# Attention outputs kept as channels by queries, and other turns written as column-tiled products with the unit matrix

### Which function is being tuned?

```python
h1 = _ln(x, n1_g, n1_b)
x = _attn(h1, h1, q1, k1, v1, o1_w, o1_b, 20) + x          # self
h2 = _ln(x, n2_g, n2_b)
x = _attn(h2, context, q2, k2, v2, o2_w, o2_b, 20) + x     # cross
h3 = _ln(x, n3_g, n3_b)
a, g = jnp.split(h3 @ ff_w1 + ff_b1, 2, axis=-1)
x = a * gelu(g) @ ff_w2 + ff_b2 + x
# second block, on the new x
hs = _mha(x @ Wq, enc @ Wk, enc @ Wv)                      # text
ca_hs1 = _mha((ca.T @ Wq_ca)[indices], x, x)               # cam
ca_hs2 = _mha(ca_hs1 @ Wq, ca @ Wk_ca, ca @ Wv_ca)
out = (hs + ca_hs2) @ Wout + b_out + x

def _attn(x, ctx, wq, wk, wv, wo, bo, heads):
    sim = jnp.einsum('bhid,bhjd->bhij', q, k) * scale
    out = jnp.einsum('bhij,bhjd->bhid', softmax(sim), v)
    return out.transpose(0, 2, 1, 3).reshape(b, n, heads * dh) @ wo + bo
```

### Which lines change?

In self and cross, the sums of the exponentials are spread over their channels by a product of a selection matrix (`pick_sum`) with `o_sb`, which stays channels by queries; VectorE takes the reciprocal of the whole 128 x 512 bank in place and multiplies `o_sb` by it. `out` takes `o_sb` as it is, so `outT` and the copy to `oT` fall away, and the output weights are loaded into the rows of that layout in 40 small transfers. The remaining turns of 32-bit data by `turn` and of the context are products with the unit matrix, 32 columns at a time. Some places of the plan are moved, and the wait for the biases is split off.

```diff
...
-    "outT": 6.5,
-    "out": 9.2,
+    "out": 7.2,
     "lnT1": 15.5,
     "q": 19.8,
-    "outTc": 6.5,
-    "outc": 8.7,
+    "outc": 7.4,
...
-    "cam2_4": 23.7,
+    "cam2_4": 22.2,
...
+    "NM_dve_0": 1.0,
+    "MT_pe_0": 1.4,
+    "MT_act_0": 2,
+    "MD_sp_0": 2.2,
...
-    "mx_step_2": 1,
+    "mx_step_2": 0.5,
...
+        for i, (n, g) in enumerate((n, g) for n in ("o1", "o2") for g in range(5)):
+            self.sp.append((AT["weights_o"] + AT["weights_o_by"] * i, ("weights_o", n, g)))
...
     def after_self(self, b, end):
-        self.plain(end + AT["outT"], "outT", "self", b)
...
-        o_tok = ring("o_tok", 2, [128, TT, D])
+
+        o_tok = [w_kctx[:, :].rearrange("p (t d) -> p t d", t=TT), sb("o_tok", [128, TT, D])[:, :, :]]
+
+        pick_sum = sb("pick_sum", [128, 2, 128])
...
-                        for n in ("o1", "o2", "Wout"):
-                            sp.dma_start(wide[n][0:HALF, :, :], w[n].rearrange("(c p) n -> p c n", c=2)).then_inc(w_rest, 16)
+                        sp.dma_start(wide["Wout"][0:HALF, :, :], w["Wout"].rearrange("(c p) n -> p c n", c=2)).then_inc(w_rest, 16)
...
+                elif name == "weights_o":
+
+                    n, g = args
+                    sp.wait_ge(cleared, max(CLEARED_NO[w_o] for w_o in ("o1", "o2")))
+                    half, place = SELF.o_place[g]
+                    for k in range(GH):
+                        sp.dma_start(wide[n][HW * k + 9 * place:HW * k + 9 * place + 8, half, :], w[n][8 * (GH * g + k):8 * (GH * g + k) + 8, :])\
+                            .then_inc(w_rest, 16)
...
+            def turn_cols(to, src, unit):
+
+                for j in range(0, src.shape[1], 32):
+                    last = nc.tensor.matmul(to[j:min(j + 32, src.shape[1]), :], src[:, j:min(j + 32, src.shape[1])], unit, start=True, stop=True)
+                return last
+
             def turn(bank, src, n_tiles, rows):
 
                 for t in range(n_tiles):
@@ -894,7 +923,7 @@
                         to = bank[0:HALF if last_one else 128, c * 256 + t * 128:c * 256 + t * 128 + rows]
                         flat = src[0:rows, :, :].rearrange("p t d -> p (t d)")
                         first = t * D + c * HALF
-                        last = nc.tensor.transpose(to, flat[:, first:first + (HALF if last_one else 128)], ident[0:rows, 0:rows])
+                        last = turn_cols(to, flat[:, first:first + (HALF if last_one else 128)], ident[0:rows, 0:rows])
...
-                        last = nc.tensor.transpose(bank[0:size, t * 128:(t + 1) * 128], flat[:, t * CD:t * CD + size], ident[:, :])
+                        last = turn_cols(bank[0:size, t * 128:(t + 1) * 128], flat[:, t * CD:t * CD + size], ident[:, :])
...
-                elif name == "outT":
-                    f_name, b = args
-                    bank = bank_for(*step)
-                    pe.wait_ge(*emptied_at("EVT", plan.turn_no[args]))
-                    turn(bank, o_tok[0 if f_name == "self" else 1], TT, 128)
                 elif name == "out":
                     k, b = args
                     all_weights()
                     bank = bank_for(*step)
-                    before = ("outT", ("self", "cross")[k], b)
-                    pe.wait_ge(*emptied_at(*before))
-                    project_tok(bank, oT[oT_no[before] % 2], wide[("o1", "o2")[k]])
+                    turn_w = plan.turn_no[("self", "cross")[k], b]
+                    pe.wait_ge(*emptied_at("EVT", turn_w))
+                    project_tok(bank, o_sb[turn_w % 2][:, :].rearrange("p (c t) -> p c t", c=2), wide[("o1", "o2")[k]])
...
                     pe.wait_ge(o_read, turn_w + 1)
+                    if f.dh == 8:
+                        pe.wait_ge(ident_ready, 1)
+                        for half in range(2):
+                            last = project(bank[:, half * N:(half + 1) * N], pick_sum[:, half, :], o_sb[turn_w % 2][:, half * N:(half + 1) * N],
+                                           start=True, stop=True)
+                        last.then_inc(misc_full, 1)
+                        continue
...
+                    by_tile = ident[:, :].rearrange("p (k r) -> p k r", k=GH)
+                    for half in range(2):
+                        n = sum(1 for place in SELF.o_place if place[0] == half)
+                        to = pick_sum[:, half, :].rearrange("p (k r) -> p k r", k=GH)
+                        nc.vector.tensor_copy(to[:, :, 0:9 * n].rearrange("p k (s c) -> p k s c", c=9),
+                                              by_tile[:, :, 0:9 * n].rearrange("p k (s c) -> p k s c", c=9)[:, :, :, 8:9].broadcast_to([128, GH, n, 9]))
+                        nc.vector.tensor_copy(to[:, :, 9 * n:HW], by_tile[:, :, 8:9].broadcast_to([128, GH, HW - 9 * n]))
...
-                    to = o_cam if f is CAM else o_tok[0 if f is SELF else 1 if f is CROSS else b % 2]
-                    view = bank[0:f.n_q, 0:nqt * 256].rearrange("p (t e k c) -> p t e k c", t=nqt, e=2, c=HW)
+                    to = o_cam if f is CAM else o_tok[b % 2]
                     over = recip[turn_w % 2]
                     if f.dh == 8:
-                        sets = [(e, sum(1 for place in f.o_place if place[0] == e)) for e in range(2)]
-                        for e, n in sets:
-                            by_set = view[:, :, e, :, 0:9 * n].rearrange("p t k (s c) -> p t k s c", c=9)
-                            last = nc.vector.reciprocal(over[:, :, 12 * e:12 * e + GH * n].rearrange("p t (k s) -> p t k s", s=n), by_set[:, :, :, :, 8])
-                        link(last)
-                        for t in range(nqt):
-                            for e, n in sets:
-                                by_set = view[:, t, e, :, 0:9 * n].rearrange("p k (s c) -> p k s c", c=9)
-                                heads = to[:, t, 96 * e:96 * e + GH * 8 * n].rearrange("p (s k c) -> p k s c", k=GH, c=8)
-                                factor = over[:, t, 12 * e:12 * e + GH * n].rearrange("p (k s) -> p k s", s=n)
-                                last = nc.vector.tensor_tensor(heads, by_set[:, :, :, 0:8], factor.unsqueeze(3).broadcast_to([128, GH, n, 8]), ALU.mult)
-                        last.then_inc(emptied["D"], 1)
+                        link(nc.vector.reciprocal(bank[:, :], bank[:, :]))
+                        nc.vector.tensor_tensor(o_sb[turn_w % 2][:, :], o_sb[turn_w % 2][:, :], bank[:, :], ALU.mult).then_inc(emptied["D"], 1)
...
-                        pool.wait_ge(w_rest, 16 * N_REST)
+                        pool.wait_ge(w_bias, 16 * N_BIAS)
...
```

More of the change, by code:

```diff
@@ L177 @@
     "rows_act": -27,
+    "NM_dve_0": 1.0,
+    "MT_pe_0": 1.4,
+    "MT_act_0": 2,
+    "MD_sp_0": 2.2,
+    "NM_dve_1": 1.6,
+    "MT_pe_1": 2.5,
+    "MT_act_1": 3.5,
+    "MD_sp_1": 3.5,
+    "NM_dve_2": 1.6,
+    "MT_pe_2": 2.5,
+    "MT_act_2": 3.5,
+    "MD_sp_2": 3.5,
     "self_0": -40.5,
@@ L205 @@
     "weights_0": -40,
+    "weights_o": -6,
+    "weights_o_by": 2.5,
     "weights_1": -4,
@@ L378, in attention @@
                 self.dve.append((at + AT["mx_read"] + 0.3 * (j % f.tiles), ("MX", *key)))
[L379 to L382, removed]
+            own = f"_{c}" if c < len(FIRST_CHUNKS) else ""
+            self.dve.append((end + AT["NM_dve" + own], ("NM", c)))
+            self.pe.append((end + AT["MT_pe" + own], ("MT", c)))
+            self.act.append((end + AT["MT_act" + own], ("MT", c)))
+            self.sp.append((end + AT["MD_sp" + own], ("MD", c)))
     def norm(self, k, b, at):
@@ L438, in after_cross @@
     def after_cross(self, b, end):
-        self.plain(end + AT["outTc"], "outT", "cross", b)
         self.plain(end + AT["outc"], "out", 1, b)
@@ L573, in two_blocks @@
         cakv_scr = [nc.dram_tensor(f"cakv_scr_{b}", [CA, 2 * D], F32, kind="Internal").ap() for b in range(B)]
-        w_first, w_ctx, w_in, w_rest = (sem(n) for n in ("w_first", "w_ctx", "w_in", "w_rest"))
+        w_first, w_ctx, w_in, w_bias, w_rest = (sem(n) for n in ("w_first", "w_ctx", "w_in", "w_bias", "w_rest"))
         laid, laid_ctx, laid_late, cleared = (sem(n) for n in ("laid", "laid_ctx", "laid_late", "cleared"))
@@ L615, in two_blocks @@
         hT_no = {s[1:]: i for i, s in enumerate(s for s in plan.act if s[0] == "lnT" or s[0:2] == ("hi", "xT"))}
-        oT_no = {s: i for i, s in enumerate(s for s in plan.act if s[0] in ("outT", "cam2T", "hsumT"))}
+        oT_no = {s: i for i, s in enumerate(s for s in plan.act if s[0] in ("cam2T", "hsumT"))}
         rows_no = {(f.name, b): i for i, (f, b) in enumerate((f, b) for f, b, _ in runs if f is not CAM)}
@@ L743, in load_rows @@
                 queue.dma_start(k_to[start:start + copies * f.dh, :], k_src).then_inc(done, 16)
-        N_FIRST, N_CTX, N_LATE, N_REST = 1 + 2 + 3, 3 + 2, 4 + 2, 4 + 2 + 3 + 4
+        N_FIRST, N_CTX, N_LATE, N_BIAS, N_REST = 1 + 2 + 3, 3 + 2, 4 + 2, 4, 2 + 1 + 2 * 20 + 4
         LAID, LAID_CTX, LAID_LATE = 4, 3, 2 * 2
@@ L778, in _ @@
                     if args[0] == 0:
```

(9 more changed lines are left out.)

### Where does the old version spend its time?

How to read it: one execution, slowest core, us unless ns; L and a number is a source line. 1 busy time by engine, 2 the same in 40 slices (tenths; PEclk the granted TensorE clock), 3 DMA queues, 4 the chain that set the end, 5 groups by cost and what they waited for, 6 DMA issues and landing times.

```text
span 853.1 us, 24589 instructions
## 1 busy us (share of the span) xinstructions
PE 771.5 (90%) x10074; PEld 404.1 (47%) x10074; DVE 588.9 (69%) x1227; ACT 528.6 (62%) x1069; POOL 265.7 (31%) x295
## 2 busy tenths in 40 slices
PE   8779999889898888989999999989899998999996
PEld 6434444444343334444444444445445565555554
DVE  7676776658777776676767676767438657777772
ACT  4236666646555666767676666767766655656654
POOL 6653565652344211131221122131414312111111
PEclk9969999989899999999999999999999999999999
DMA  6552434333334121111111111110333333444410
GB/s 140 147 151 75 131 106 114 80 116 85 99 95 122 38 66 37 36 42 37 37 45 48 49 47 51 37 26 19 86 87 100 92 99 110 130 119 126 134 33 16
DMA packets 65771, 68.40 MB, mean 80 GB/s; under 512 B 16088, under 2 KB 59740, under 8 KB 63932
## 3 DMA queue, kind: packets, MB, share of 16 engines
q1 hardware_dynamic: 64988, 66.04, 28.0%
q10 hardware_dynamic: 672, 0.80, 0.3%
HBM read 46.61 MB, written 19.78 MB: 78 GB/s over the span
## 4 chain that ended last, share of the span: by engine, by line
PE 66%; DVE 19%; ACT 8%; issue 5%; POOL 1%; DMA 0%; ACTq 0%; DVEq 0%; POOLq 0%
PE misc L886 26%; PE o_bank L1138 14%; PE mx_bank L1082 11%; DVE neg_max L1376 10%; PE st_bank L1113 9%; ACT probs L1297 3%; DVE rest L1352 2%; PE misc L897 1%; ACT hT L1192 1%; PE misc L1149 1%; PE misc L1060 1%; PE misc L1061 1%; DVE x_sb L1358 1%; PE misc L1094 1%; DVE ctx_sb L1438 1%
## 5 line engine op out<-in xcount | busy, mean ns | idle before, releaser
L1376 DVE TENSOR_REDUCE neg_max<-mx_bank 128x1 f32<-128x512 f32 (+3 forms) x640 | 412.2, 683 | 166.1 <-PE mx_bank L1082 165.1
L1297 ACT ACTIVATE probs<-st_bank 128x512 f32<-128x512 f32 (+1 forms) x672 | 357.2, 570 | 176.0 <-PE st_bank L1113 174.1
L1082 PE MATMUL mx_bank<-k_rows,q_rows 48*128 48x256 bf16 (+2 forms) x768 | 180.5, 346 | 29.6 <-DVE neg_max L1376 25.5
L1138 PE MATMUL o_bank<-probs,v_rows 128*32 128x256 f32 (+2 forms) x2688 | 177.4, 380 | 1.1 <-ACT probs L1297 1.0
L1113 PE MATMUL st_bank<-q_rows,k_rows 64*128 64x256 bf16 (+1 forms) x1216 | 150.2, 278 | 12.1 <-ACT probs L1297 10.8
L1082 PEld LDWEIGHTS mx_bank<-k_rows,q_rows 48*128 48x128 bf16 (+1 forms) x768 | 49.8, 95 | 122.2 <-DVE neg_max L1376 90.4
L1113 PEld LDWEIGHTS st_bank<-q_rows,k_rows 64*128 64x128 bf16 (+1 forms) x1216 | 58.6, 98 | 101.1 <-issue 49.5
L1138 PEld LDWEIGHTS o_bank<-probs,v_rows 128*32 128x32 f32 (+1 forms) x2688 | 74.9, 111 | 61.3 <-issue 29.0
L886 PE MATMUL misc<-hT,w_ff 128*32 128x256 f32 x1280 | 77.4, 381 | 3.2 <-ACT hT L1192 3.2
L1510 POOL TENSOR_TENSOR ff_buf<-ff_buf 128x1280 f32<-128x1280 f32 x8 | 23.2, 2898 | 120.7 <-DVE ff_buf L1367 120.7
L886 PEld LDWEIGHTS misc<-hT,w_ff 128*32 128x32 f32 x1280 | 39.6, 110 | 31.0 <-ACT hT L1192 5.2
(11 more groups left out here) (132 smaller groups left out, 960.1 us busy)
## 6 DMA issues: line engine op xcount, KB each, us to landing
ctx_scr<-ff_buf SPq DMA_DIRECT2D x16, 384.0 KB, 3.6
k_rows<-ctx_scr SPq DMA_DIRECT2D x16, 240.0 KB
k_rows<-ctx_scr SPq DMA_DIRECT2D x24, 160.0 KB
kc_rows<-xT_scr SPq DMA_DIRECT2D x48, 80.0 KB
k_rows<-ctx_scr SPq DMA_DIRECT2D x8, 480.0 KB
qk_parts<-cakv_scr SPq DMA_DIRECT2D x8, 480.0 KB, 4.1
qk_scr<-qk_parts SPq DMA_DIRECT2D x16, 192.0 KB, 3.0
k_rows<-ctx_scr SPq DMA_DIRECT2D x8, 320.0 KB
```

The costliest lines, as they stand in the source:

```text
L1082: last = nc.tensor.matmul(mx_bank[no % MX_BANKS][0:n_q, r * f.nk:(r + 1) * f.nk], q_of(f, b)[row:row + f.rows, slot, q0:q0 + n_q], k_of(f, ...
L1138: last = nc.tensor.matmul(o_bank[HW * k:HW * (k + 1), half_of * f.nq:(half_of + 1) * f.nq], v_tile(f, b, kt, ks, GH * g + k), probs[0:ks, ...
L1297: nc.scalar.activation(probs[:, u % P_RING, k, 0:2 * f.nq], bank[:, 0:2 * f.nq], ACT.Exp, scale=f.scale).then_inc(exp_done, 1)
L1376: nc.vector.tensor_reduce(neg_max[c % 2][0:f.n_q, col:col + f.per_bank], mx_bank[no % MX_BANKS][0:f.n_q, 0:f.per_bank * f.nk].rearrange("p ...
```

### How long did it take before?

| what | value |
|---|---|
| time, median of 3 (lowest, highest) | 858.28 us (857.74, 859.47) |
| profiled execution: time, span | 854.92 us, 853.1 us |
| TensorE busy | 771.5 us (90%) |
| VectorE busy | 588.9 us (69%) |
| ScalarE busy | 528.6 us (62%) |
| GpSimd busy | 265.7 us (31%) |
| chain that ended last | PE 66%, DVE 19%, ACT 8%, issue 5% |
| granted TensorE clock, mean | 0.977 of full speed |

### Did it help?

Change in run time: +7.1%.

The changed kernel takes 919.95 us (917.25 to 922.39); the kernel before, timed beside it, 858.73 us. The ratio is 1.0713 (95% interval 1.0675 to 1.0751): 61 us slower.

What follows compares the result with a forecast made beforehand. TensorE, busy 90% of the span, was taken to set the pace, in a chain of waits with VectorE's row maxima (69%). Net 16 x 1.7 - 12 = +15 us gave 873 us, 848 to 893 in 8 of 10 cases.

Steps and rivals of the forecast that it cites:

- the side: Whole kernel: predicted slower than before, chance 0.72, against 0.24 for faster and 0.04 for the same.
- The length of the reciprocal: VectorE's normalisation after each attention: at an estimated 6.3 ns per element, 512 elements per partition take about 3.3 us.
- The stall: After each of 16 attentions: of 3.0 us more division, TensorE hides under half, leaving 1.7 us of stall.
- late row maxima: On VectorE: the longer normalisation, 3.0 us more each time in one piece, delays the row maxima.
- The other turns as products: Remaining turns on TensorE: 16 short products instead of four, counted as even.
- The gain of 12 us: After 16 attentions: dropping the second four turns saves TensorE 9.3 us, dropping ScalarE's copies 2.6 us of TensorE idling.
- the 60 ns per product: Evacuation on TensorE: eight column-tiled products of 256 columns at 60 ns each take 0.48 us, no more than before.

### Why was the prediction wrong: the side was right, the size was not?

The time was forecast at 873 us, 15 us slower, and was 920 us, 61 us slower.

Main cause: one VectorE instruction, the reciprocal of 128 x 512 elements at the end of each of the 16 self and cross attentions. With a multiplication of the same shape in its place, which leaves the division out, the changed kernel took 867 us, 53 us less, and the reciprocal alone, put into the kernel before, made that 55 us slower.

- The length of the reciprocal was forecast at about 3.3 us from three small ones of 8, 16 and 24 elements, and was 3.36 us. That slope, 5.4 to 7.4 ns per element, held over a factor of 20, though it would have allowed 2.8 to 3.8 us: 256 and 512 elements took 1766 and 3363 ns, 6.2 ns per element. The Trainium skill ("VectorE: DVE Perf Modes", "First, the fixed hardware budget") calls the reciprocal an iterative divide with a repeat count of 8; a cost far above the 0.69 us of a product of this size agrees with that in kind.
- The stall was forecast at 1.7 us per attention, since TensorE would hide the rest behind its banks of scores. This term was too small: against the multiplication, TensorE stood idle 34.4 us more in the profiled executions, 2.15 us per attention, where 16 x 1.7 = 27 us were forecast. The forecast had the wait come by late row maxima, and that is the smaller part. Waits for the divided rows or for the bank that they hold came to 25.5 us in the changed kernel and 1.3 us with the multiplication: all small steps share two `misc` banks, the division holds one for 4.07 us, and TensorE takes its work in order, so it stood 2.92 us before the context's product that needed that bank. Waits for the row maxima grew from 33.7 to 45.3 us against the kernel before: in two of the eight self attentions, with 2.35 and 2.62 us, and in about half of a cross attention's wait (0.89 us) they were what TensorE waited for.
- The clock was left out of the sum altogether, and this is the largest single term that was missing. In the stretch of the self attentions the granted clock fell from 0.96 to 0.89: directly behind five of the nine pauses of 2.3 to 2.9 us TensorE came back at the lower of its two levels, 1.2 instead of 2.4 GHz, and the same 32 output products took 2.36 us instead of 1.29 us. With filler products in the pauses, which nobody reads, that stretch's clock was 0.97 and the kernel became 13.8 us faster (906 us); and the same products kept TensorE busy 14.9 us longer with the reciprocal than with the multiplication. So some 14 us of the reciprocal's 53 are the clock and some 34 us the waits; the last few are not assigned. The Trainium skill ("TensorE: Matmul & The Clock Gate", "Part 1: The HAM clock gate") describes two rates and a gate that recent activity opens; the filler run, with its clock of 0.97 instead of 0.89, agrees.
- The other turns as products were counted as even with transposes. They cost 8.8 us: with transposes put back the kernel took 911 us. A 32-bit product is recorded as two instructions, so a turn of 15 products is 30 instructions and 1.07 us of the timeline, against 0.66 us for four transposes in the kernel before, both at full clock. The Trainium skill ("TensorEngine Tiling (Array Packing)", "Restrictions") says that column tiling rules out the transpose mode for 32-bit input; no run here tests that, as the turns are written as plain products, and the filler's five 32-bit products without column tiles are recorded doubled too, as ten.
- The gain of 12 us from the dropped second turn and its copy did not show. With the cheap multiplication and the transposes, what is left of the change took 0.9993 (0.9967 to 1.0019) of the time before. One step of it was mispriced: the 60 ns per product that the forecast used was 60 ns per recorded instruction, half a product, so the spreading products took 1.07 us and not 0.48 us, against 0.66 us for the transposes that they replace; 16 x 0.41 = 6.6 us of the 16 x 0.66 = 10.6 us that the second turns give back are gone by it. In the cross attentions, at full clock, a gain of 0.7 us each did show (4.8 us in seven), near the 12 / 16 = 0.75 us of the forecast; the stretch of the self attentions became 9.1 us longer, at a clock of 0.93 instead of 0.96. These are single executions, and why the clock was lower there stays open; the multiplication and the product behind it, which hold the bank for 1.39 us instead of 1.04 us, are one candidate.

The sum closes, as the two parts taken back add up: missing were 26 us on the reciprocal (53 instead of 16 x 1.7 = 27), 9 us on the turns and 11 us of a gain that was not there, together 46 us, and 15 + 46 = 61 us.

### What carries over to other kernels?

A reciprocal on VectorE is paid by the element along the partition, so a layout that saves a turn but puts 512 divisors on a partition instead of 24 + 16 can cost more than the turn. A long instruction on an engine that idles a third of the time is not free when it holds one of two shared banks: look for the next step that takes that bank again. Price a pause of TensorE with the slower products that can follow it, and count products by the profile's records, not by the code's calls.

### What did the hardware show that was not expected?

- Behind pauses of 2.3 to 2.9 us TensorE often, but not always, came back at half clock, directly behind five of nine: of three pauses of 2.92 us before the same product of the context, two were followed by 1.93 us for it and one by 1.07 us. With half the reciprocal, whose waits were at most 2.2 us, the clock in the stretch of the self attentions was still 0.90, against 0.96 in the kernel before. In the cross attentions, with waits of 0.9 us, it stayed at 0.99 to 1.00.
- The 32-bit products counted here are recorded as two instructions each, with column tiles of 32 (256 records for 128 products) and without (10 for 5): 15 products turn 256 x 160 values in 1.07 us, four transposes in 0.66 us.
- The cost of a reciprocal on VectorE goes with the elements per partition: 1766 ns for 256, 3363 ns for 512.
